# The front of the last layer in one block of four chunks, with rows scattered into full-size expert regions

### Which function is being tuned?

```python
def _L1_ffn_ref(x, Wr, W1s, b1s, W2s, b2s, W1p, b1p, W2p, b2p):
    shared = gelu(x @ W1s + b1s) @ W2s + b2s
    rw = jax.nn.softmax(x @ Wr, axis=-1)              # 8 experts
    topw, topi = jax.lax.top_k(rw, 2)
    topw = topw / jnp.sum(topw, axis=-1, keepdims=True)
    mask = jnp.sum(jax.nn.one_hot(topi, E) * topw[..., None], axis=-2)
    h = gelu(jnp.einsum('bsd,edf->bsef', x, W1p) + b1p)   # d = 128, f = 512
    priv = jnp.einsum('bsef,efd->bsed', h, W2p) + b2p
    return shared + jnp.einsum('bsed,bse->bsd', priv, mask)
x = x + _L1_ffn_ref(_layernorm(x), ...)
```

### Which lines change?

The residual of the LSTM, the statistics, the normalisation, the logits, the choice of experts, the ranks, the scatter and the shared expert become one block without barriers. Its front works in four chunks of 8 groups. TensorE transposes straight from Y. ScalarE normalises each row once into XA, which lies over Y, and XA is kept for the transposes of the logits, the scatter and the shared expert. Each expert has a region of 16,896 rows in the scratch tensor, so that a slot is the expert's start plus the rank so far, and the rows of a chunk are sent as soon as that chunk is ranked. The end of each expert's rows is padded by a DMA of 512 rows at the place found, instead of all 72 blocks filled beforehand. The choice compares logits without a softmax; the weights of the pair are a sigmoid of the difference. The split of the expert weights moves to the block of the graph convolution, goes to DRAM, and is loaded back over XA as its rows are released by the scatter, the last expert after the last group. The loop over the shared expert's groups is unrolled. The private experts have 71 blocks, each loaded from a start that SyncE reads from a table.

```diff
-BLOCKS = 2 * TOKENS // BLOCK + E1
-SLOTS = BLOCKS * BLOCK
+BLOCKS = 2 * TOKENS // BLOCK + E1 - 1
+REGION = TOKENS + BLOCK
+SLOTS = E1 * (REGION + BLOCK)
...
         rows_dram = nc.dram_tensor("rows_scratch", (SLOTS, ROW), F32, kind="Internal").ap()
-        outs_dram = nc.dram_tensor("outs_scratch", (2 * TOKENS + SLOTS, D), F32, kind="Internal").ap()
+        outs_dram = nc.dram_tensor("outs_scratch", (2 * TOKENS + (BLOCKS + 1) * BLOCK, D), F32, kind="Internal").ap()
+        halves_dram = nc.dram_tensor("halves_scratch", (E1 + 1, P, 2 * EW), F32, kind="Internal").ap()
...
-        Y = take(B * D)
+        Y = take(B * ROW)[:, 0:B * D]
...
-                with sp.Fori(0, BLOCKS) as j:
-                    sp.dma_start(rows_dram.rearrange("(n q p) c -> p n q c", p=P, q=NQ)[:, bass.ds(j, 1)],
-                                 fill[:, :, :]).then_inc(s_fill, 16)
+                for e in range(E1):
+                    at = E1 * REGION + e * BLOCK
+                    sp.dma_start(rows_dram[at:at + BLOCK, :].rearrange("(q p) c -> p q c", p=P), fill[:, :, :])\
+                        .then_inc(s_fill, 16)
...
             @block.sync
             def _(sp):
                 sp.dma_start(lstm_sb, lstm).then_inc(s_lstm, 16)
+                for e in range(2):
+                    sp.dma_start(raw[:, e, :], ffn1[:, e * EW:(e + 1) * EW]).then_inc(s_raw[e], 16)
+                for e in range(E1 + 1):
+                    sp.wait_ge(wlow_ready, e + 1)
+                    sp.dma_start(halves_dram[e], halves.rearrange("p h c -> p (h c)").bitcast(F32)).then_inc(s_kept, 16)
+                    if e + 2 < E1 + 1:
+                        sp.dma_start(raw[:, e % 2, :], ffn1[:, (e + 2) * EW:(e + 3) * EW]).then_inc(s_raw[e % 2], 16)
+                sp.wait_ge(s_kept, 16 * (E1 + 1))
+            @block.gpsimd
+            def _(pool):
+                part = halves.rearrange("p (l h) c -> p l h c", h=2)
+                for e in range(E1 + 1):
+                    full = raw[:, e % 2, :].rearrange("p (l c) -> p l c", l=2)
+                    pool.wait_ge(s_raw[e % 2], 16 * (e // 2 + 1))
+                    if e > 0:
+                        pool.wait_ge(s_kept, 16 * e)
+                    nc.gpsimd.tensor_copy(part[:, :, 0, :], full).then_inc(whigh_ready, 1)
+                    pool.wait_ge(whigh_ready, e + 1)
+                    nc.gpsimd.tensor_tensor(part[:, :, 1, :], full, part[:, :, 0, :].bitcast(F32), ALU.subtract)\
+                        .then_inc(wlow_ready, 1)
...
         free()
         take = carve()
-        hT = take(2, W)
-        with nc.Block() as block:
...
-            @block.scalar
-            def _(act):
-                h_ready.open(act)
-                with act.Fori(0, G // 2) as it:
-                    for u in range(2):
-                        g = it * 2 + u
-                        act.wait_ge(t_done.sem, t_done.done(g - 2))
-                        nc.scalar.copy(hT[:, u, :], Y[:, cols(g)]).then_inc(h_ready.sem, 1)
...
-            @block.vector
-            def _(dve):
-                x_ready.open(dve)
-                def body(t):
-                    if t.has(0):
-                        g, v = t.group(0)
-                        dve.wait_ge(t_done.sem, t_done.done(g))
-                        nc.vector.tensor_tensor(X[:, cols(g)], X[:, cols(g)], psT[v][:, :], ALU.add)\
-                            .then_inc(x_ready.sem, 1)
...
-            @block.sync
-            def _(sp):
-                sp.dma_start(biases.rearrange("p a b -> p (a b)"), ffn1[:, (E1 + 1) * EW:FFN1_COLS]).then_inc(s_bias, 16)
-                for e in range(E1 + 1):
-                    if e >= 2:
-                        sp.wait_ge(low_ready, e - 1)
-                    sp.dma_start(raw[:, e % 2, :], ffn1[:, e * EW:(e + 1) * EW]).then_inc(s_raw[e % 2], 16)
-                sp.wait_ge(s_bias, 16)
...
-        free()
-        take = carve()
-        xa = [take(NB, ROW) for _ in range(2)]
-        idx = [take(2, NB, dt=I32) for _ in range(2)]
...
-        def unit(k):
-            return (k + 3) // FK, (k + 3) % FK
+        CHUNKS = 4
+        GC = G // CHUNKS
+        BC = B // CHUNKS
+        sel1, sel2, tq, tw, place = (take(BC, E1) for _ in range(5))
...
+            def over_shared(body):
+                for at in range(-3, G + 1):
+                    body(Turn(at // 2, at % 2, at))
+            def batches(c):
+                return slice(c * BC, (c + 1) * BC)
+            @block.sync
+            def _(sp):
+                sp.dma_start(biases.rearrange("p a b -> p (a b)"), ffn1[:, (E1 + 1) * EW:FFN1_COLS]).then_inc(s_bias, 16)
+                sp.dma_start(WS.rearrange("p h c -> p (h c)").bitcast(F32), halves_dram[E1]).then_inc(s_ws, 16)
+                sp.wait_ge(tables_ready, 1)
+                for e in range(E1):
+                    at = sp.value_load(counts_i[0:1, 0, e:e + 1], min_val=0, max_val=E1 * REGION)
+                    sp.dma_start(rows_dram[bass.ds(at, BLOCK), :].rearrange("(q p) c -> p q c", p=P), fill[:, :, :])\
+                        .then_inc(s_tail, 16)
+                for e in range(E1):
+                    g = ((e + 1) * 4 * FK * D - 1) // (NB * ROW)
+                    sp.wait_ge(t_done.sem, t_done.done(g))
+                    sp.wait_ge(s_rows[g % 2], PER * (g // 2 + 1))
+                    if g > 0:
+                        sp.wait_ge(s_rows[(g - 1) % 2], PER * ((g - 1) // 2 + 1))
+                    sp.dma_start(WB[:, e].rearrange("p h c -> p (h c)").bitcast(F32), halves_dram[e]).then_inc(s_wb, 16)
+                sp.wait_ge(s_tail, 16 * E1)
+                sp.wait_ge(s_bias, 16)
+                sp.wait_ge(s_wb, 16 * E1)
             @block.gpsimd
             def _(pool):
-                rows_sent.open(pool)
-                pool.wait_ge(s_fill, 16 * BLOCKS)
...
-                def body(t):
-                    if t.has(0):
-                        g, v = t.group(0)
-                        pool.wait_ge(xa_ready.sem, xa_ready.done(g))
-                        pool.sem_inc(groups_taken, 1)
...
-                over_groups(pool, body, ahead=0, behind=1)
+                pool.wait_ge(s_fill, 16 * E1)
+                for g in range(G):
+                    v = g % 2
+                    pool.wait_ge(placed, g // GC + 1)
+                    if g >= 2:
+                        pool.wait_ge(s_rows[v], PER * (g // 2))
+                    for b in range(g * NB, (g + 1) * NB):
+                        for k in range(2):
+                            at = slot[:, k, b:b + 1].bitcast(U32)
+                            nc.gpsimd.indirect_dma_start(rows_dram, bass.IndirectOffsetOnAxis(ap=at, axis=0),
+                                                         XA[:, b, :], None).then_inc(s_rows[v], 16)
+                for v in range(2):
+                    pool.wait_ge(s_rows[v], PER * (G // 2))
...
-                def norm(g, v):
-                    dve.wait_ge(t_done.sem, t_done.done(g - 2))
...
-                    nc.vector.tensor_copy(idx[v], slot[:, bass.ds(g * NB, NB), 0:2].rearrange("p b k -> p k b"))
-                    nc.vector.tensor_copy(xa[v][:, :, D:D + 2].bitcast(I32), slot[:, bass.ds(g * NB, NB), 1:3])\
-                        .then_inc(xa_ready.sem, 1)
+                link(ts(first, cst("rank1"), -float(REGION), float(E1 * REGION), ALU.mult, ALU.add))
+                def add_h(g):
+                    dve.wait_ge(h_turned, g + 1)
+                    tt(X[:, cols(g)], X[:, cols(g)], psH[g % 2][:, :], ALU.add).then_inc(x_added, 1)
+                def stats(g):
+                    dve.wait_ge(x_added, g + 1)
...
+                def deviation(c):
+                    s = batches(c)
+                    dve.wait_ge(root_ready, c + 1)
+                    link(nc.vector.reciprocal(RSTD[:, s], NT[:, 1, s]))
+                    link(tt(NT[:, 1, s], RSTD[:, s], RSTD[:, s], ALU.mult))
+                    link(tt(NT[:, 1, s], NT[:, 1, s], NT[:, 0, s], ALU.mult))
+                    link(ts(NT[:, 1, s], NT[:, 1, s], -0.5, 1.5, ALU.mult, ALU.add))
+                    link(tt(RSTD[:, s], RSTD[:, s], NT[:, 1, s], ALU.mult))
+                    stt(NBIAS[:, s], MEAN[:, s], -1.0, RSTD[:, s], ALU.mult, ALU.mult).then_inc(rstd_ready, 1)
+                def residual(c):
+                    for g in range(c * GC, (c + 1) * GC):
+                        add_h(g)
+                        if g > c * GC:
+                            stats(g - 1)
+                        if c > 0 and g == c * GC + 1:
+                            deviation(c - 1)
+                    link(stats((c + 1) * GC - 1))
+                    variance(c)
...
+                def first_of_largest(values, largest, chosen):
+                    link(red(largest, values, AXX, ALU.max))
+                    link(tt(tq, values, wide(largest), ALU.is_equal))
+                    link(tt(tw, tq, ranks, ALU.mult))
+                    link(red(m, tw, AXX, ALU.max))
```

(270 more changed lines are left out.)

112 lines of the change are left out of this document (23 added, 89 removed).

### Where does the old version spend its time?

How to read it: one execution, slowest core, us unless ns; L and a number is a source line. 1 busy time by engine, 2 the same in 40 slices (tenths; PEclk the granted TensorE clock), 3 DMA queues, 4 the chain that set the end, 5 groups by cost and what they waited for, 6 DMA issues and landing times. The chain is left out here.

```text
span 2847.5 us, 52537 instructions
## 1 busy us (share of the span) xinstructions
PE 2368.5 (83%) x13188; PEld 1954.8 (69%) x13188; DVE 2164.7 (76%) x5293; ACT 1700.3 (60%) x2826; POOL 612.7 (22%) x600
## 2 busy tenths in 40 slices
PE   3997986999999999789898996827777799999950
PEld 3995953888888889567797773315565577777740
DVE  7666965778788865777787889776665699999969
ACT  1551333888888734778787873403333488888840
POOL 0000000000000000000000002217777456666640
PEclk7997997999999999999999995858888899999975
DMA  3000000910000000000000001001111122222239
GB/s 138 0 0 0 0 18 21 226 28 0 0 0 0 0 30 0 0 0 0 1 0 1 0 1 38 29 13 52 50 49 50 45 79 80 78 81 81 77 89 313
DMA packets 135205, 118.83 MB, mean 42 GB/s; under 512 B 13040, under 2 KB 119664, under 8 KB 133872
## 3 DMA queue, kind: packets, MB, share of 16 engines
q1 hardware_dynamic: 113136, 73.60, 10.1%
q0 software_dynamic: 17408, 36.21, 3.8%
q10 hardware_dynamic: 4608, 8.39, 0.8%
HBM read 54.12 MB, written 64.03 MB: 41 GB/s over the span
## 5 line engine op out<-in xcount | busy, mean ns | idle before, releaser
L251 PE MATMUL bank<-t 128*128 128x512 f32 (+1 forms) x2008 | 833.3, 415 | 82.4 <-DVE t L1410 70.7
L252 PE MATMUL bank<-t 128*128 128x512 f32 (+1 forms) x2008 | 784.0, 390 | 0.0
L253 PE MATMUL bank<-t 128*128 128x512 f32 (+1 forms) x2008 | 783.1, 390 | 0.0
L251 PEld LDWEIGHTS bank<-t 128*128 128x128 f32 x2008 | 391.9, 195 | 191.8 <-issue 67.8
L253 PEld LDWEIGHTS bank<-t 128*128 128x128 f32 x2008 | 390.2, 194 | 77.2
L252 PEld LDWEIGHTS bank<-t 128*128 128x128 f32 x2008 | 392.3, 195 | 54.5
L1377 ACT ACTIVATE t<-bank,t 128x512 f32<-128x512 f32 (+1 forms) x504 | 295.3, 640 | 89.2 <-PE bank L253 66.0
L1979 POOL DMA_INDIRECT outs_scratch<-t x288 | 297.1, 1031 | 212.2 <-DMA outs_scratch<-t 103.2
L1744 POOL DMA_INDIRECT rows_scratch<-t x256 | 263.9, 1031 | 188.0 <-DVE t L1781 107.2
L2099 ACT ACTIVATE t<-bank,t 128x512 f32<-128x512 f32 x288 | 197.7, 686 | 45.0 <-PE bank L253 44.6
L1134 POOL COPY t<-t 128x24 f32 x32 | 20.4, 639 | 912.8 <-PEq L77 488.9
(11 more groups left out here) (240 smaller groups left out, 4120.9 us busy)
## 6 DMA issues: line engine op xcount, KB each, us to landing
rows_scratch<-fill SPq DMA_DIRECT2D x72, 264.0 KB, 6.1
t<-rows_scratch SPq DMA_DIRECT2D x72, 264.0 KB, 2.9
t<-outs_scratch SPq DMA_DIRECT2D x64, 256.0 KB, 4.2
X<-xT_dram SPq DMA_DIRECT2D x8, 1024.0 KB, 14.0
out_dram<-X ACTq DMA_DIRECT2D x32, 256.0 KB, 3.9
t<-ffn_dram SPq DMA_DIRECT2D x9, 512.0 KB, 3.5
outs_scratch<-t POOLq DMA_INDIRECT x288, 2.3
rows_scratch<-t POOLq DMA_INDIRECT x256, 2.3
```

The costliest lines, as they stand in the source:

```text
L251: nc.tensor.matmul(dst, w_low, x_high, start=start, stop=False)
L252: nc.tensor.matmul(dst, w_high, x_low, start=False, stop=False)
L253: return nc.tensor.matmul(dst, w_high, x_high, start=False, stop=stop)
```

### What were the times without the change?

| what | value |
| --- | --- |
| time, median of 3 (lowest to highest) | 2840.57 us (2839.74 to 2842.16) |
| the profiled execution's span | 2847.5 us |
| PE busy | 2368.5 us (83%) |
| VectorE busy | 2164.7 us (76%) |
| ScalarE busy | 1700.3 us (60%) |
| GpSimd busy | 612.7 us (22%) |
| mean granted TensorE clock | 0.907 of full speed |

### What happened to the run time?

Change in run time: -4.5%.

The changed kernel takes 2714.72 us (median of four, 2710.90 to 2716.01) against 2841.36 us (2839.74 to 2843.22) on the same chip: a ratio of 0.9548 with a 95% interval of 0.9535 to 0.9561, or 126.6 us less. The two profiled executions have spans of 2847.5 and 2713.7 us. The span of before lies 6 us above the median time. Its 256 scatters took 344.6 us, while those of the four other profiled kernels that send all of them took 337 to 340; sums are therefore taken from the medians, and the traces say where.

The account below looks back on a forecast made before the run. It took the kernel as bound first by a serial front, then by GpSimd's scatter: 2840.6 - 124 (private experts earlier) - 6.7 (one block fewer) + 3 (weight split and table reads) = 2713 us, range 2680 to 2755.

Parts of the forecast that it names:

- The scatter bounds the stage before the change: Stage before the private experts: 256 scatters, 1903.55 to 2247.09 us at 1.35 us each, set its length; TensorE busy 261 of 355.
- The start of the first scatter: Front: first scatter near 1705 + 70 = 1775 us, after three chunks' statistics and the first chunk's logits, choice and ranks.
- the 3 us for the moved weight split: Graph convolution's stage: the weight split beside it and the table reads cost perhaps 3 us.
- The end of the last scatter: GpSimd's scatter: the last one ends near 1775 + 346 = 2121 us.
- The rest of the front: Front after the first scatter starts: should end near 1850 us.
- 216 us and a ramp: Shared expert behind the front: some 216 us plus a ramp, at about the private experts' 6.7 us per group.
- The claim that it would stay just inside the scatter: Shared expert: runs beside the scatter and ends just before it, the scatter's end being near 2121 us.
- The behind: After the last scatter: loading the last expert's weights and a barrier add about 10 us before the private experts.
- The 124 us: Private experts: start near 2131 us instead of 2255, 124 us saved.
- The other side: GpSimd beside a dense VectorE: 2.0 us per scatter, ending near 2290 us, 2885 us in all; slower given 0.05.

### Why was the prediction right?

It forecast 2713 us in a range of 2680 to 2755; the kernel takes 2714.72 us, 126.6 less than before.

**The main cause.** The change gains because the 256 scatters of GpSimd, each 1.3 us of that engine's time, begin 122.5 us earlier (first scatter at 1781.1 instead of 1903.6 us in the traces) and because their end decides when the private experts may start. Changing only when they may begin shows it: with all of them held until the whole front was done, the first scatter moved by 95.8 us and the time by 92.0, to 2806.76 us. Of the 126.6 us, about 92 are thus the streaming by chunks. They need a shared expert that keeps up: it ends 5.3 us ahead of the last scatter. The other 34.6 are what the held kernel still gains on the one before. By the traces, its first scatter is at 1876.9 instead of 1903.6 us, 26.7 earlier, since the front is shorter; with one block of the private experts fewer it takes 501.0 instead of 510.4 us from their first load to that of the final sum, 9.4 less; and the way from the last scatter to the first load is 2.0 us longer.

**The scatter bounds the stage before the change: right.** That was read from 256 scatters that fill 344 us while TensorE is busy for 261 of 355. With a third of the shared expert's products in the kernel before, TensorE's busy time fell to 163 us and the time did not move (2837.9 us, a ratio of 0.9981 to 1.0001). Nor did GpSimd wait for another engine: its 344.6 us are 263.9 of scatters, 73.8 between them and 7.0 for its own rows.

**The start of the first scatter: right.** 70 us were expected from the start of the front, 43 for three chunks of sums, statistics and chains, and 25 to 30 for the first chunk's logits, choice and ranks. Measured from the first instruction of the front were 71.1: VectorE finished the three chunks at 1752.3 us, 42 after the front began, waited 15.1 us for the logits, and placed the chunk in another 13. The front itself began 4.7 us later than before, which the 3 us for the moved weight split were to cover. In the graph convolution's stage, where the split now runs, VectorE's normalisation takes 474 ns per instruction in the mean instead of 340. The longest of them takes 2.49 us (347 ns before), about as long as one of GpSimd's subtractions (2.36 us), and behind the last split they take 340 again. The stage takes 142.3 us instead of 137.7.

**The end of the last scatter: right.** 2121 us was forecast, 2121.4 came, though by two errors: the start was 6 us late and the scatter took 340 us instead of 346. The longer figure was taken from a profiled execution of before that ran above its median; in the four other profiled kernels that send all 256 they took 337 to 340.

**The two steps that were mis-sized.** The rest of the front was to end near 1850 us; the last slots stand at 1877.3. The 1850 was given without a sum, and so without a term for TensorE in the front, yet VectorE waits there 58.2 us in four waits, because a group's transposes and logits take TensorE 2.45 us at a granted clock of 0.50 to 0.53, 20 us per chunk. And the shared expert was to take 216 us and a ramp (the filling of its pipeline), at the private experts' 6.7 us per group; it goes at 7.2 us per group and ends at 2116.1. TensorE waits in each group some 0.6 us for VectorE's last sum before the transposes back. The claim that it would stay just inside the scatter held by 5 us, where the forecast's own figures (1850 and 216 against 2121) left 55 less the ramp. Neither error reached the time, since the scatter still ended last; with 5 us to spare, that was luck. With half of the scatters taken out the kernel gained only 10.1 us (2704.65 us): there the shared expert ended the stage.

**The behind: right.** 10 us were put down for the last expert's weights and the barrier, and the first load came 8.1 us after the last scatter's issue (6.2 before the change). The 124 us that the private experts were to start earlier are 124.9 in the traces, but both figures lean on the profiled execution of before that ran long. Against the trace of the kernel before with a third of the products, in which the private experts start at 2247.8 us, it is 118.3. That the sum came within 2 us is in part luck: the 3 us for the weight split, which the later start of the front already holds, offset a saving that was put too high.

**The other side: it did not come.** The fear was that scatters beside a dense VectorE would take half again as long, 2.0 us from one to the next. In the changed kernel a scatter took 979 ns of GpSimd in the mean in the front and 1027 ns beside the shared expert, with 0.30 us to the next; the kernel before had 1031. With the scatters held until the front was done, the last 77 ran behind the shared expert, when the other engines had nothing to do: they took 957 ns, against 1023 beside the shared expert. Running beside the rest thus costs a scatter 7%, not half, and about 12 us over 177 of them; which engine or transfer costs it was not separated. The Trainium skill, "SBUF — State Buffer", section "SBUF: two separate sides", tells of a DMA issued from GpSimd that goes from about 620 ns to about 3100 beside a `tensor_copy` of VectorE, because VectorE holds the port that its descriptors need. The trace here shows nothing of that size for these scatters. What it does show is the reverse direction with GpSimd's tensor instructions: the 340 ns that became 474.

**What is not shown.** How much of the 26.7 us of shorter front comes from dropping the softmax, from ScalarE's normalisation or from the barriers was not separated. Nor was it tried whether a front without VectorE's 15 us waits would gain; by the run with half of the scatters no more than about 10 us could come of an earlier scatter alone, unless the shared expert's start moves as well.

### What carries over to other kernels?

When one engine streams a fixed number of fixed-cost instructions that a later stage waits for, find its first instruction and its last: moving the first forward is worth its full shift as long as nothing else comes to the end later, and one edit of a single wait measures that shift. Work out the next limit as carefully as the first, with the waits of its own chain and the clock of its own stretch, since the gain stops there: here it lay only 5 us behind the first. Work taken off the path and put beside another stage is not free; here that stage took 4.6 us longer.

### What did the runs show of the hardware?

With a third of the matmuls in the shared expert, TensorE was busy for 139 of the 233 us instead of 211 and was granted 0.73 instead of 0.98 of its clock there (0.65 instead of 0.83 in the kernel before, busy for 163 of 355 us instead of 261). The mean matmul of 512 columns grew from between 393 and 418 ns to between 525 and 573. The shared expert ended only 12 us earlier; TensorE's wait for VectorE's sum had grown from 18.0 to 72.9 us. How much of the missing gain is the clock and how much VectorE was not separated.

A TensorE without a gap is not yet one at its higher clock: in the front it was busy for 19.00 of 19 us with fp32 transposes of 128x128 and fp32 products of 8 columns, and the granted clock stayed at 0.50.

GpSimd's subtraction of 128x1024 elements (2.36 us) can hold up a VectorE instruction for about its whole length: a normalisation of 128x128 that took 335 to 347 ns in the kernel before took up to 2.49 us beside it. Four normalisations of VectorE and the subtraction that they met, in the graph convolution's stage of the changed kernel (start, us):

```profile
1050.17 3.26 DVE L234 TENSOR_SCALAR t<-X,MEAN,RSTD 128x128 f32 x4
1050.48 2.35 POOL L1198 TENSOR_TENSOR t<-t 128x1024 fp32r<-128x1024 f32 x1
```

The four take 3.26 us there, and 1.10 us where GpSimd is not subtracting (from 1054.54 us).
